# A graph layer with batch norm and layer norm: the row offset computed by tensor_scalar, and another order of the gather rounds on GpSimd

## What was changed

Two places change. In the last stage the one instruction on both tiles of a pair, `(mean * -1) * rstd` with `rstd` as a second tensor, becomes one instruction for each tile, `(mean * rstd) * -1`, in which `rstd` is given as a scalar for each row. In the main stage, a Pool round of two steps did copy, offset, gather for the first tile and then the same for the second; now it does both copies, both offsets, both gathers. The waits move with the work: the two waits for free slots stand ahead of the copies, the two waits for edge rows ahead of the offsets, and so both ahead of the first gather.

```diff
--- before.py
+++ after.py
@@ -465,19 +465,25 @@
                 g0, g1 = rounds(pool, p)
                 with pool.Fori(g0, g1) as g:
                     def gather(turn):
+                        cols, steps, landed = [], [], (g // AHEAD) * 16 + 16
                         for t in range(ROUND):
                             s = turn * ROUND + t
                             beyond = g - g0 - counts[t] > -1
                             col = cols0[t] + (g - g0)
                             col = (col + beyond * (NOTHING - col)).with_bounds(min_val=0, max_val=COLS - 1)
-                            step = g * ROUND + t
-
-                            pool.wait_ge(m_done, step + 1)
-                            pool.wait_ge(e_landed[s], (g // AHEAD) * 16 + 16)
+                            cols.append(col)
+                            steps.append(g * ROUND + t)
+
+                            pool.wait_ge(m_done, steps[t] + 1)
                             nc.gpsimd.tensor_copy(idx[s][:], src_col[:, bass.ds(col, 1)]).then_inc(idx_copied, 1)
-                            nc.gpsimd.tensor_tensor(rel[:, s:s + 1], dst_col[:, bass.ds(col, 1)], tile_off[:, bass.ds(tiles[t], 1)], ALU.subtract).then_inc(rel_done, 1)
+                        for t in range(ROUND):
+                            s = turn * ROUND + t
+                            pool.wait_ge(e_landed[s], landed)
+                            nc.gpsimd.tensor_tensor(rel[:, s:s + 1], dst_col[:, bass.ds(cols[t], 1)], tile_off[:, bass.ds(tiles[t], 1)], ALU.subtract).then_inc(rel_done, 1)
+                        for t in range(ROUND):
+                            s = turn * ROUND + t
                             pool.wait_ge(s_cols, 1)
-                            pool.wait_ge(idx_copied, step + 1)
+                            pool.wait_ge(idx_copied, steps[t] + 1)
                             nc.gpsimd.indirect_dma_start(
                                 out=mess[:, s, :], out_offset=None, in_=x,
                                 in_offset=bass.IndirectOffsetOnAxis(ap=idx[s][:, 0:1], axis=0),
@@ -1022,8 +1028,10 @@
                 dve.wait_ge(std_done, q + 1)
                 v.reciprocal(rstd[0:rows, t, 0:tiles], std[0:rows, t, 0:tiles]).then_inc(rstd_done, 1)
                 dve.wait_ge(rstd_done, q + 1)
-                v.scalar_tensor_tensor(shift[0:rows, t, 0:tiles], mean_var[0:rows, t % 2, 0:tiles, 0], -1.0,
-                                       rstd[0:rows, t, 0:tiles], ALU.mult, ALU.mult).then_inc(shift_done, 1)
+                for a in range(tiles):
+                    last = v.tensor_scalar(shift[0:rows, t, a:a + 1], mean_var[0:rows, t % 2, a, 0:1], rstd[0:rows, t, a:a + 1], -1.0,
+                                           ALU.mult, ALU.mult)
+                last.then_inc(shift_done, 1)
 
             def row_stats(q, t, tiles, rows):
                 dve.wait_ge(s_bn, BN_DONE)
```

## The computation

```python
msg = relu(x[src] + edge_attr)
agg = segment_sum(msg, dst, num_segments=N)
h = x + agg
h = x + (relu(h @ W1 + b1) @ W2 + b2)
h = (h - h.mean(axis=0)) * rsqrt(h.var(axis=0) + 1e-5) * gamma + beta   # over rows
out = layernorm(x + h, axis=-1, eps=1e-5)                               # over columns
```

## The kernel as it stood

| | before |
|---|---|
| median of three executions | 868.68 us (860.57, 868.68, 869.4) |
| the profiled execution's own time | 864.85 us |
| its span in the trace | 863.1 us |
| busy: TensorE matmul, VectorE, ScalarE, Pool | 726.1, 600.9, 366.0, 397.6 us |
| mean DMA rate in 400 to 600 us | 178 GB/s |
| in 690 to 730 us | 25 GB/s |
| in 730 to 820 us | 374 GB/s |
| in 820 to 863 us | 282 GB/s |
| VectorE busy in 690 to 730 us | 39.97 us, 15 instructions |
| 78 Pool multiplications of the last stage | 1262 ns each |

### Its profile

One profiled execution on the slowest core, in us unless ns is written; L12 is line 12 of the kernel. 1 busy time (PEld: TensorE's weight loads), 2 busy tenths in 40 slices (PEclk: granted clock), 3 DMA queues, 4 the chain that ended last, 5 costly groups with the idle time before them and its releaser, 6 DMA issues.

```text
span 863.1 us, 19982 instructions
## 1 busy us (share of the span) xinstructions
PE 726.1 (84%) x3747; PEld 555.7 (64%) x3748; DVE 600.9 (70%) x1230; ACT 366.0 (42%) x739; POOL 397.6 (46%) x504
## 2 busy tenths in 40 slices
PE   2289999999999999999999997774796912889995
PEld 2179989889989899898989885561586300222331
DVE  6246776776776877778787776553563499788987
ACT  2135445445455454555545443332332002444555
POOL 1344435334334434366466466577400895567000
PEclk8589999999999999999999999885596565797997
DMA  4566766766566665777868778889602103999996
GB/s 150 119 143 155 190 160 160 189 154 162 131 159 168 172 131 110 171 182 157 205 164 188 167 160 176 182 186 188 120 3 69 53 0 92 407 407 373 328 325 237
DMA packets 82595, 150.89 MB, mean 175 GB/s; under 512 B 8896, under 2 KB 9054, under 8 KB 82574
## 3 DMA queue, kind: packets, MB, share of 16 engines
q0 software_dynamic: 19296, 35.14, 26.9%
q1 hardware_dynamic: 39886, 74.58, 25.3%
q10 hardware_dynamic: 23392, 40.97, 14.6%
HBM read 121.79 MB, written 28.87 MB: 175 GB/s over the span
## 4 chain that ended last, share of the span: by engine, by line
PE 52%; issue 16%; DMA 9%; DVE 8%; POOLq 6%; POOL 5%; ACT 2%; SPq 1%; ACTq 1%; DVEq 0%
PE ps_z L718 21%; PE ps_o L728 19%; DMA out_dram<-u_out 4%; POOL idx L477 4%; PE ps_turn L705 3%; POOLq L285 3%; DVE stats L1050 3%; PE ps_sum L695 2%; PE ps_sum L696 2%; DMA x_in<-in_x_dram 2%; DVE u_out L1043 2%; POOLq L477 2%; DMA x_tail<-in_x_dram 2%; PE ps_o L772 1%; ACT u_out L649 1%
## 5 line engine op out<-in xcount | busy, mean ns | idle before, releaser
L481 POOL DMA_INDIRECT mess<-in_x_dram,idx x134 | 228.3, 1704 | 82.0 <-issue 74.1
L477 POOL COPY idx<-src_col 128x1 int32 x134 | 87.0, 649 | 238.2 <-issue 119.0
L573 ACT ACTIVATE z_full<-ps_z,b_col 128x256 f32<-128x256 f32 (+1 forms) x160 | 75.3, 471 | 220.1 <-PE ps_z L718 216.5
L908 DVE TENSOR_TENSOR zT_lo<-z_full,zT_hi 128x256 fp32r<-128x256 f32 (+1 forms) x160 | 66.6, 418 | 118.5 <-ACT zT_hi L574 118.5
L888 DVE SCALAR_TENSOR_TENSOR m_lo<-mess,m_hi 128x512 fp32r<-128x512 f32 x134 | 91.9, 686 | 60.9 <-ACT m_hi L550 60.9
L504 POOL TENSOR_TENSOR store<-store,bn_a 128x512 f32 (+1 forms) x78 | 96.2, 1262 | 80.3 <-ACT bn_a L636 49.6
L728 PE MATMUL ps_o<-w_hi,zT_hi 128*128 128x512 f32 x316 | 128.7, 407 | 1.2 <-DVE zT_lo L908 1.2
L728 PE MATMUL ps_o<-w_lo,zT_hi 128*128 128x512 f32 x316 | 124.6, 394 | 0.0
L728 PE MATMUL ps_o<-w_hi,zT_lo 128*128 128x512 f32 x316 | 124.3, 393 | 0.0
L550 ACT ACTIVATE m_hi<-mess 128x512 fp32r<-128x512 f32 x134 | 78.6, 631 | 86.9 <-DMA mess<-in_x_dram,idx 76.6
L695 PE MATMUL ps_sum<-m_hi,onehot 128*128 128x512 f32 x134 | 61.9, 462 | 57.0 <-DVE onehot L890 57.0
(11 more groups left out here) (161 smaller groups left out, 1107.0 us busy)
## 6 DMA issues: line engine op xcount, KB each, us to landing
mess<-in_edge_attr_dram SPq DMA_DIRECT2D x134, 256.0 KB, 3.7
x_in<-in_x_dram ACTq DMA_DIRECT2D x39, 512.0 KB
x_tail<-in_x_dram ACTq DMA_DIRECT2D x39, 512.0 KB, 5.4
out_dram<-u_out SPq DMA_DIRECT2D x39, 512.0 KB, 5.0
h_spilled<-store SPq DMA_DIRECT2D x16, 512.0 KB
store<-h_spilled SPq DMA_DIRECT2D x16, 512.0 KB, 7.9
mess<-in_x_dram,idx POOLq DMA_INDIRECT x134, 5.4
store<-in_L_gnn_W_dram SPq DMA_DIRECT2D x2, 1024.0 KB, 6.9
```

The costliest lines, as they stand in the source:

```text
L477: nc.gpsimd.tensor_copy(idx[s][:], src_col[:, bass.ds(col, 1)]).then_inc(idx_copied, 1)
L481: nc.gpsimd.indirect_dma_start(out=mess[:, s, :], out_offset=None, in_=x, in_offset=bass.IndirectOffsetOnAxis(ap=idx[s][:, 0:1], axis=0), ...
L573: nc.scalar.activation(z_full[:, f % 2, 0:cols], ps_z[f % 2][:, 0:cols], ACT.Relu, bias=b1_col[:, f:f + 1])
```

## On the chip

Run time went down by 7.1%.

| | before | after |
|---|---|---|
| median | 869.04 us (860.57 to 869.91) | 805.77 us (805.39 to 806.25) |
| ratio, 95% interval | | 0.9293 (0.9234 to 0.9351) |
| span of the profiled execution | 863.1 us | 803.7 us |
| Pool's first multiplication of the last stage | 671.15 us | 649.01 us |
| from there to the end of the span | 191.9 us | 154.7 us |

The traces are 59.4 us apart: 22.1 us ahead of the last stage, 37.2 us in it. The forecast had 5 us for the first part and 36 us for the second. Beside the later runs the kernel before was run again, with medians of 867.41, 866.09 and 866.24 us.

A forecast was written before the change was run, and what follows sets the result against it. The prediction took the last stage's first offset to be stalled by Pool's multiplications, and Pool to set the main stage's pace from about 455 to 610 us. Sum: 868.7 - 36 - 5 = 828 us, range 812 to 854 us.

The forecast's parts named there:

- the stall of the first offset goes: Last stage: with one tensor operand and a scalar a row, the 37.68 us first offset no longer waits for Pool; 36 us off.
- the doubled instruction costs nothing that is seen: Last stage: the second small instruction adds at most 6 us on VectorE, offset by other waits and hidden under transfers; 0.
- the term for the main stage: Main stage, Pool setting the pace from about 455 to 610 us: adjacent gathers save 5 us.
- a saving of 0.6 us a round: Main stage: of a 5.56 us Pool round, the 0.61 us idle ahead of a gather may be hidden with gathers adjacent.
- 28 rounds at most: Main stage: at most 28 Pool rounds save 0.6 us each, 17 us in all.
- a third of the 17 us let through by TensorE: Main stage: TensorE, close behind Pool, gives about a third of the 17 us: 5 us.

## Review

### Why the prediction was right in the last stage and wrong in the main stage

**Outcome.** The change took the kernel from 869.04 to 805.77 us, ratio 0.9293 (0.9234 to 0.9351). The main cause, worth about 38 us when made alone (867.41 to 829.52 us), is that VectorE's row offset no longer reads a second tensor from SBUF: before, the first of these tiny instructions stood for 37.68 us while Pool made its multiplications on SBUF back to back, and everything behind it on VectorE stood too. The second cause, worth about 20 us alone (867.41 to 847.05 us), is that the two gathers of a Pool round now follow each other. The forecast was 828 us with a range from 812 to 854: the direction was right, the size too small by 22 us, and the time outside the range. In the traces 22.1 us were saved ahead of the last stage, where 5 us were forecast, and 37.2 us in it, where 36 us were forecast.

**Right: the stall of the first offset goes.** The forecast read it from two durations under the same Pool run, 0.15 us for the reciprocal with one tensor input and 37.68 us for the offset with two, and from the end of the stall at the end of Pool's run. It took off 36 us; the last stage became 191.9 - 154.7 = 37.2 us shorter. With the tensor operand put back in the new shape, one element a row and one instruction for each tile, the kernel took 844.29 us and the pair of offsets 39.50 us. With the old instruction kept and Pool made to wait for the offsets among all pairs, the kernel took 805.13 us and the longest offset 1.10 us. So neither the shape nor the instruction by itself was slow: the form with two SBUF tensor inputs and a gapless run of Pool had to meet. VectorE's sum, with one tensor in SBUF and one in PSUM, TensorE's result memory, took 1.27 us for two under such a run. No run gave the old instruction its second tensor from a place other than SBUF.

The Trainium skill says under "SBUF — State Buffer", section "Who interferes with whom", that a VectorE instruction with two SBUF inputs contends with a GpSimd instruction that reads SBUF, and that one outside the two-port modes with at most one SBUF input does not. These runs agree: 0.20 to 0.215 us for every offset with one tensor input, also under 66 us of unbroken Pool work. The same page of the Trainium skill says under "Summary: rules for kernel authors" that the second of the two to issue blocks until the first finishes. Here it was blocked through the rest of a run of 44 Pool instructions, 42.66 us of 53.80 us in the longest case, not for the one instruction of 1.26 us that it met.

**Right: the doubled instruction costs nothing that is seen.** Two offsets take 0.34 us together where one took 0.16. With the old single instruction and Pool held back, the kernel took 805.13 us, with the doubled one 805.77 us: the ranges of the two, 804.37 to 805.97 and 805.39 to 806.25, overlap.

**Wrong: the term for the main stage, 5 us where some 20 were measured.** With the order of Pool's rounds changed alone, the kernel took 20.4 us less. Three steps made this term: a saving of 0.6 us a round, 28 rounds at most, and a third of the 17 us let through by TensorE.

- TensorE was said to stand close behind Pool, and to let only a third of the saving through. This is the step that failed: what Pool saved while TensorE set the pace was not lost, it stayed as a lead. Between 371 and 482 us of the kernel before, ScalarE's loads of x, one a pair, came 2.5 to 2.7 us earlier after the change and no more, as TensorE's steps of 13.9 us held them; TensorE was busy in all of the 105 us from 375 to 480 us, before and after. The same rounds of Pool (two gathers each, counted back from the last gather) came 2.99 us earlier at 375 us, 14.72 us at 495 us and 24.43 us at 617 us, the last. With the order changed alone the last two were 14.04 and 23.11 us.

  So Pool entered the last five whole steps over the pairs, from 482 to 621 us, with 14.72 - 2.71 = 12.0 us more of a lead over TensorE. These steps went from 138.6 to 119.0 us. Their saving of 19.6 us is the 12.0 us of lead, and 24.43 - 14.72 = 9.7 us saved in their own rounds, less the 24.43 - 22.35 = 2.1 us by which Pool's last round gained more than the load of x behind it. TensorE does set a floor in the first two of them, which went from 15.6 to 13.9 us and gave 1.7 us each; the three longest, 23.3, 26.2 and 57.8 us, gave 6.1, 4.6 and 5.6 us.
- The saving of a round was put at 0.6 us. On average it was 0.63 us: (24.43 - 2.99) / 34. The size is right partly by luck, for the reason given was only half of it. The idle time between the two gathers of a round fell by 0.3 us, from 0.61 to 0.30 us, and did not vanish; the copy and the offset, some 0.35 us of work behind the first gather, moved from between them. Together the second gather came 1.88 us after the first in place of 2.57. With the gathers adjacent but copy and offset of each tile left together, the kernel took 806.28 us, so it is the adjacency, not the new order of the copies.
- The number of rounds was put at 28 at most. The saving grew over 34 rounds, from 375 us on, as the lead counts those in which TensorE still set the pace.

Another 2 us were saved at the start of the kernel, which the forecast left out. The third load of x came at 65.15 us before and at 63.10 us after; in the six kernels with the new order of rounds it stands at 61.7 to 63.1 us, in the two with the old order at 64.8 and 65.2 us.

**Not settled.** The two hunks alone save 37.9 and 20.4 us, 58.3 in all, and together 63.3 us. Of this, 869.04 - 867.41 = 1.6 us is the kernel before itself, whose executions lie between 860.57 and 871.46 us. Another part is in the traces. With Pool's order changed alone the last stage took 196.1 us, 4.2 us more than before. The offset that waited ended some 54 us after Pool's first multiplication in both, with Pool's run; what came behind it took 142.3 us against 138.1 us, and from 20 to 60 us behind that end the DMA engines moved 379 GB/s against 407 GB/s. Why they moved less is open. The wait itself was longer (42.66 us against 37.68 us) only because the offset came up sooner, 11.2 us after Pool's first multiplication in place of 16.2. TensorE's products ahead of it took 1.12 us a pair there and 2.07 us before. Its granted clock was 0.92 in those 11 us, against 0.50 in 14 us before, the level of 1.2 GHz; ahead of both it had been busy for about three quarters of 30 us, so these rows do not show why the clocks differ.

### What to carry to other kernels

When a tiny VectorE instruction has an absurd duration, look at what GpSimd does at the same moment and count the SBUF tensors that each reads; turning one of them into a scalar for each row, or leaving GpSimd no long run without a wait, is worth the whole stall. An engine that runs ahead of its consumers is not free: pacing only a part of it moves the stall to where it next runs free. To price a saving on an engine that feeds another, follow the start of the same piece of work on both through the kernel, not an average of one stretch. What the feeding engine saves while the other sets the pace stays as a lead, as far as free slots let it, and is paid out in later steps in which the other waits for it.

### What the runs showed of the hardware that was not expected

- The blocked VectorE instruction did not get in between two Pool instructions. It waited for 39.50 us as two instructions of one element a row, for 42.66 us as one of two elements, and in both cases until Pool's run of 44 multiplications (53.8 us) was over. In the run with Pool held back among the kept pairs only, it waited for 32.74 us while Pool passed from pair to pair through semaphore waits that were already fulfilled. Those waits left no gap that let it in.
- Pool lost nothing by the contention: 1262 ns a multiplication before, 1261 ns after.
- Two indirect DMAs in a row on Pool mostly have 0.30 us of idle time between them; with a copy and an offset ahead of the second there were 0.61 us and the small instructions besides.
